# A dequantising adaLN block on one core: LoRA loaded in two parts, modulation computed as rows and turned

## The chip, the cores and the metric

One core of a Trainium2 chip. The metric is the device time of one launch in microseconds (us). The engines are TensorE (PE; PEld is its weight load), VectorE (DVE), ScalarE (ACT) and GpSimd (POOL); SyncE (SP) issues all DMA transfers here, and SPq is its queue of issues. Lower is better.

## The reference, cut to what matters

```python
mod = (silu(c) @ wmod).reshape(8, 6, 1, 512)       # c [8,512], wmod [512, 6*512]
sa, ca, ga, sb, cb, gb = (mod[:, i] for i in range(6))
ga, gb = sign(ga)*max(|ga|, .25), sign(gb)*max(|gb|, .25)
h = layernorm(x) * (1 + ca) + sa                   # x [8, 256, 512]
q, k, v = (lin_lora(h, dequant(codes_attn[i]), A[i], B[i]) for i in range(3))
x1 = h + lin_lora((q + k + v) / 3, dequant(codes_attn[3]), A[3], B[3])
d = lin_lora(silu(lin_lora(x1, gate)) * lin_lora(x1, up), down)   # all three from codes, width 1792
x = x + ga * (x1 + d)
h = layernorm(x) * (1 + cb) + sb
x = x + gb * (silu(h @ Wg.T) * (h @ Wu.T)) @ Wd.T                 # plain fp16 weights, width 1792
# dequant: NF4[codes] times one scale for each block of 64;  lin_lora: x W.T + (x A.T) B.T, rank 16
```

## The kernel before

The attention part is linear, so the kernel folds q+k+v and o into one 512x512 matrix before any token is touched. The four quarters u of the attention codes (each 128 partitions x 2048: q, k, v and the transposed o) are turned into weights by arithmetic: DVE clips the integers three times (`clip_a(u, f)`), ACT squares seven times (`square_a(u, i)`), DVE multiplies (`product_a(u, f)`, its f=0 form being `scaled_a(u)`, which applies the scales). PE then makes `prep_attn(u)`: the LoRA product of A and B (L1136, L1139) plus the three weight sums (`prep_sums`, L1148, L1151). ACT and DVE split the sums in a high and a low fp16 part (`attn_high`, `attn_low`), and `fold(u)` multiplies them into the folded matrix in banks 0 to 3.

LoRA operands: one tensor `lora` [128, 1472] is loaded (L275), DVE splits it in high and low fp16 (`lora_hi`, L906; `lora_lo`, L908), both are written to a DRAM scratch (L284, L286), and read back in pieces into the right partitions: six pieces for attention (`put_attn`), twelve for the MLP (`put_mlp`). Columns 0 to 511 belong to attention, 512 to 1471 to the MLP. `lora_raw`, `lora_hi` and `lora_lo` lie in the region where the normalised activations `hT` are later written, and that is why DVE waits for `lora_out` ahead of `ln_modulate(0, 0)`.

Modulation: six kinds n, in the order sa, ca, sb, cb, ga, gb, with weights `wm[n]` (1 MB each, `load_wmod(n)`). Kinds 0 and 1 are computed as columns (`mod_columns`, L1108: the weight is the stationary operand, 8 columns move, 16 products a kind); kinds 2 to 5 as rows for all batches (`mod_wide`, L1117: the 8 conditions are stationary in 40 columns, 512 columns move, 4 products a kind). An fp32 matmul shows as two instructions in the trace.

SP issues every transfer from one list, in order, and its waits stop all that stands behind them. Each engine runs its own list in order:

```python
            sp.wait_ge(lora_out, 64)      # SP, ahead of the six attention pieces
            dve.wait_ge(lora_out, 64)     # DVE, ahead of ln_modulate(0, 0)
            dve.wait_ge(modT_ready, 2)
            ln_modulate(0, 0)
            product_a(2, 0)
```

PE's list begins: `mod_columns(0)`, `mod_columns(1)`, wait for `put_attn`, `prep_attn(0)`, `mod_wide(2)`, `mod_wide(3)`, `ln_transpose(0)` (L1184), `prep_attn(1)`, `mod_wide(4)`, `mod_wide(5)`, `ln_transpose(1)`, `fold(0)`, `prep_attn(2)`, `fold(1)`, `prep_lora(3)`, `fold(2)`, `prep_sums(3)`. After some 80 us the token work begins, in which PE goes on to the end almost without a stop.

Of the kernel before, what the change touches and what calls it, by code (L numbers as in the profile page):

```python
# [5 lines left out]
P = 128  # L6
NB, SEQ, H, I, R = 8, 256, 512, 1792, 16
T = NB * SEQ
KT = H // P
MT = I // P  # L10
# [7 lines left out]
LW = 1472  # L18
# [5 lines left out]
LS = 16.0  # L24
# [24 lines left out]
def adaln_kernel(nc, x, cond, wmod, codes_a, scales_qkv, scales_o, codes_m, scales_m, lora, ffn_gu, ffn_d,  # L49
# [8 lines left out]
    with ctx:  # L58
# [8 lines left out]
        def sem(name):  # L67
            return ctx.enter_context(nc.semaphore(name))
# [51 lines left out]
        def sq_a(f, u):  # L120
# [10 lines left out]
              for reg, at in ((X1, 0), (X1, 8192), (HID, 16384), (HID, 24576), (DQ, 4 * MU * 4), (HID, 40960))]  # L131
# [19 lines left out]
                  [view(SR, 4096, f16, 2 * H), view(SR, 6144, f16, 2 * H)]]  # L151
        modB = view(DQ, MT * 2 * H * 2, f32, 2 * 2 * H).rearrange("p (s c n) -> p s c n", s=2, c=2)
        mod_rows2 = view(HID, 53248, f32, H)
        gate_rows = view(HID, 55296, f32, H)
# [23 lines left out]

        ident_ready, cond_in, cs_ready, lora_in, lora_clear, lora_split, lora_out, put_attn, put_mlp = map(
            sem, ["ident_ready", "cond_in", "cs_ready", "lora_in", "lora_clear", "lora_split", "lora_out",  # L180
                  "put_attn", "put_mlp"])
        scq_in, mod_done, row_done, modT_ready, clamp_step, gates_out = map(
            sem, ["scq_in", "mod_done", "row_done", "modT_ready", "clamp_step", "gates_out"])
        wide_ready, plus_ready, rows2_ready, rows2_out = map(
            sem, ["wide_ready", "plus_ready", "rows2_ready", "rows2_out"])
# [4 lines left out]
        tail_used, sq_half, half_used = map(sem, ["tail_used", "sq_half", "half_used"])  # L190
        sco_in = [sem("sco_in0"), sem("sco_in1")]
        codes_in = [sem("codes_in0"), sem("codes_in1")]
# [27 lines left out]

        LC, AT_TILES = 704, P * 704
        lora_row = [lora_dram[a, 0:AT_TILES].rearrange("(r q c) -> r q c", r=R, q=8) for a in range(2)]
# [7 lines left out]
        def _(sp):  # L230
# [34 lines left out]
            def load_scales_o(first, last):  # L265
                for h in range(2):
                    sp.dma_start(scO[64 * h:64 * h + 64, first:last].rearrange("p u n -> p (u n)"),
                                 scales_o[h:h + 1, first * H:last * H].partition_broadcast(64)
                                 .rearrange("p a n -> p (a n)")).then_inc(sco_in[int(first > 0)], 16)

# [3 lines left out]
            sp.dma_start(sc_q.rearrange("p t s -> p (t s)"), scales_qkv).then_inc(scq_in, 16)  # L274
            sp.dma_start(lora_raw, lora).then_inc(lora_in, 16)  # L275
            load_scales_o(0, 1)
            load_wmod(0)
            load_wmod(1)
            load_codes_a(1)
            load_scales_o(1, 4)  # L280

            sp.wait_ge(lora_split, 2)
            for a, src in ((0, lora_hi), (1, lora_lo)):
                sp.dma_start(lora_dram[a, 0:AT_TILES].rearrange("(p c) -> p c", c=LC), src[:, 0:LC])\  # L284
                    .then_inc(lora_out, 16)
                sp.dma_start(lora_dram[a, AT_TILES:AT_TILES + R * MT * 384].rearrange("(p n) -> p n", n=768),  # L286
                             src[0:112, LC:LW]).then_inc(lora_out, 16)
            load_codes_a(2)
            sp.wait_ge(lora_out, 64)
            sp.wait_ge(lora_clear, 3)  # L290
# [5 lines left out]
            load_x(1)  # L296
            for n in range(2, 4):
                load_wmod(n)
            load_codes_a(3)
            for n in range(4, 6):  # L300
                load_wmod(n)
            load_x(2)
            load_x(3)
            for g, (a, b) in enumerate(((0, 0), (1, 0), (0, 1))):
                part = slice(R * g, R * g + R)
                lora_piece(A_gu[part], a, 512, 128).then_inc(put_mlp, 16)
                lora_piece(B_dn[part], b, 640, 64).then_inc(put_mlp, 16)
                sp.dma_start(loraM[part, :, 0:256], lora_tiles[b][:, :, 0:256]).then_inc(put_mlp, 16)
                sp.dma_start(loraM[part, :, 256:384], lora_tiles[a][:, :, 256:384]).then_inc(put_mlp, 16)
# [125 lines left out]
        def _(pool):  # L435
# [41 lines left out]
            ln_normalise(1, 0)  # L477
            ln_normalise(1, 1)
            ln_low(1, 1, hT)
            ln_low(2, 2, hT)  # L480
# [40 lines left out]
        def _(act):  # L521
# [82 lines left out]
            for u in range(1, 4):  # L604
                for i in range(NS):
                    square_a(u, i)
# [114 lines left out]
        def _(dve):  # L721
# [29 lines left out]
            def scaled_a(u):  # L751
# [5 lines left out]
                if u >= 2:  # L757
# [3 lines left out]
                                         sc_q[:, u].unsqueeze(2).broadcast_to([P, 24, BLOCK]), ALU.add, ALU.mult)  # L761
                if u < 2:
                    dve.wait_ge(sco_in[u], 32)
# [108 lines left out]

            def mod_columns(g):
                dve.wait_ge(mod_done, 2 * g + 2)
                src = mod_bank[g][:, 0:8 * NB].rearrange("p (h c b) -> p h c b", h=2, b=NB)
                dst = modT[:, :, 8 * g:8 * g + 8].rearrange("p b (h c) -> p h c b", h=2)
                dve.tensor_copy(dst[:, 0], src[:, 0]).then_inc(modT_ready, 1)
                dve.tensor_scalar(dst[:, 1], src[:, 1], 1.0, None, ALU.add).then_inc(modT_ready, 1)

# [23 lines left out]
            for f in range(NF):  # L903
                clip_a(0, f)
            dve.wait_ge(lora_in, 16)
            dve.tensor_scalar(lora_hi, lora_raw, LS, None, ALU.mult).then_inc(lora_split, 1)  # L906
            dve.wait_ge(lora_split, 1)
            dve.scalar_tensor_tensor(lora_lo, lora_raw, LS, lora_hi, ALU.mult, ALU.subtract).then_inc(lora_split, 1)  # L908
            product_a(0, 0)
# [3 lines left out]
            product_a(0, 2)  # L913
            clip_a(1, 2)
            product_a(1, 0)
            clip_a(2, 0)
            ln_first(0)
            product_a(1, 1)
            clip_a(2, 1)
            mod_columns(0)  # L920
            product_a(1, 2)
            clip_a(2, 2)
            attn_low(0)
            mod_second()
            dve.wait_ge(lora_out, 64)
            dve.wait_ge(modT_ready, 2)
# [173 lines left out]
        def _(pe):  # L1100

            def mod_columns(n):

                pe.wait_ge(wmod_in[n], 16)
                for c in range(KT):
                    for k in range(KT):
                        at = (4 * (n % 2) + c) * NB
                        last = pe.matmul(mod_bank[n // 2][:, at:at + NB], wm[n][:, k, c * P:(c + 1) * P], csT[:, k],  # L1108
                                         start=(k == 0), stop=(k == 3))
                last.then_inc(mod_done, 1)  # L1110

# [87 lines left out]
            pe.wait_ge(cs_ready, 2)  # L1199
            mod_columns(0)  # L1200
            mod_columns(1)
            pe.wait_ge(put_attn, 96)
            prep_attn(0)
            mod_wide(2, mod_bank[1])
            mod_wide(3, mod_bank[1])
# [204 lines left out]
```

## Time and profile before

| | |
|---|---|
| median of 3 runs | 867.29 us (866.84 to 867.83) |
| profiled execution | 866.57 us, its span 864.7 us |
| PE busy in the span | 842.8 us (97%) |
| DVE, ACT, POOL busy | 464.5, 384.4, 236.2 us |
| DMA | 73.54 MB |

The span runs from the first to the last instruction; all times in rows count from its start. The granted TensorE clock is 1.000 as a mean over the span. The profiled execution is 0.72 us below the median.

### The profile page before, as it was taken

How to read it: one execution, taken by the hardware profiler on the slowest of the kernel's cores; microseconds unless marked ns; L12 is line 12 of the kernel's file. 1: busy time of each engine (PE TensorE's matmuls, PEld its weight loads, DVE VectorE, ACT ScalarE, POOL GpSimd, SP SyncE). 2: the span in 40 equal slices, each digit the busy share in tenths (PEclk: the TensorE clock that was granted, in tenths of full speed). 3: DMA queues.
4: the chain of work that ended last, by engine and by line, in shares of the span. 5: the costliest groups of instructions: out<-in, count | busy, mean ns of one | idle time of the engine just before them, and what ended most of it. 6: DMA issues, size and time to landing. Idle time of an engine off the chain costs nothing.

```text
span 864.7 us, 12103 instructions
## 1 busy us (share of the span) xinstructions
PE 842.8 (97%) x3938; PEld 392.5 (45%) x3938; DVE 464.5 (54%) x580; ACT 384.4 (44%) x459; POOL 236.2 (27%) x175
## 2 busy tenths in 40 slices
PE   4899999999999999999999999999999999999998
PEld 4434544444444444444444444444444444444443
DVE  5999857877777565577777168862121222122112
ACT  8897955777777000477777201123203303311320
POOL 2364813222222000222222224433303302311320
PEclk9999999999999999999999999999999999999999
DMA  8894022244433622122220526760120001002001
GB/s 305 336 233 122 1 74 72 69 105 103 98 93 86 159 98 84 38 74 73 74 72 11 209 57 140 150 152 0 30 85 8 1 36 36 0 12 61 0 0 49
DMA packets 57164, 73.54 MB, mean 85 GB/s; under 512 B 38160, under 2 KB 40080, under 8 KB 55600
## 3 DMA queue, kind: packets, MB, share of 16 engines
q1 hardware_dynamic: 57136, 73.18, 30.0%
q8 instruction: 16, 0.26, 0.1%
q14 instruction: 12, 0.10, 0.0%
HBM read 59.81 MB, written 4.96 MB: 75 GB/s over the span
## 4 chain that ended last, share of the span: by engine, by line
PE 92%; DMA 2%; ACT 2%; DVE 2%; SPq 1%; issue 1%; POOL 0%; POOLq 0%; DVEq 0%; ACTq 0%
PE bank L1329 22%; PE bank L1124 18%; PE bank L1125 18%; PE bank L1123 18%; PE lora_bank L1345 10%; PE bank L1117 2%; PE lora_bank L1148 1%; DMA lora_split<-hidden_region 1%; PE lora_bank L1193 1%; ACT scratch_region L576 1%; ACT dequant_region L539 1%; DMA weights_region<-gates 1%; DMA z_region<-in_codes_a 0%; PE bank L1184 0%; PE lora_bank L1151 0%
## 5 line engine op out<-in xcount | busy, mean ns | idle before, releaser
L466 POOL TENSOR_TENSOR hidden_region<-scratch_region,hidden_region 128x512 f32 x112 | 147.1, 1314 | 501.9 <-ACT hidden_region L595 501.9
L987 DVE SCALAR_TENSOR_TENSOR scratch_region<-bank,scratch_region 128x512 f32<-128x512 f32 x112 | 77.3, 691 | 234.8 <-PE bank L1329 146.1
L1329 PE MATMUL bank<-x_region,dequant_region 128*128 (+1 forms) x896 | 194.0, 379 | 0.0
L539 ACT ACTIVATE dequant_region<-dequant_region 128x1536 f32<-128x1536 f32 (+1 forms) x117 | 175.7, 1542 | 3.5 <-DVE dequant_region L741 1.4
L1123 PE MATMUL bank<-x_region,weights_region 128*128 128x512 f16 x448 | 169.8, 379 | 0.0
L1124 PE MATMUL bank<-x_region,weights_region 128*128 128x512 f16 x448 | 169.8, 379 | 0.0
L1125 PE MATMUL bank<-x_region,weights_region 128*128 128x512 f16 x448 | 169.8, 379 | 0.0
L595 ACT ACTIVATE hidden_region<-scratch_region 128x512 f32 (+1 forms) x112 | 70.4, 629 | 195.8 <-DVE scratch_region L987 195.8
L1329 PEld LDWEIGHTS bank<-x_region,dequant_region 128*128 x896 | 87.6, 98 | 105.8 <-issue 0.3
L1345 PE MATMUL lora_bank<-down_weights_region,hidden_region 128*128 128x512 f16 x448 | 97.5, 379 | 0.9 <-DVE weights_region L1079 0.9
L1123 PE MATMUL bank<-down_weights_region,hidden_region 128*128 128x512 f16 x224 | 84.9, 379 | 0.0
L1124 PE MATMUL bank<-down_weights_region,hidden_region 128*128 128x512 f16 x224 | 84.9, 379 | 0.0
L1125 PE MATMUL bank<-down_weights_region,hidden_region 128*128 128x512 f16 x224 | 84.9, 379 | 0.0
L727 DVE SCALAR_TENSOR_TENSOR dequant_region<-dequant_region 128x1536 f32<-128x1536 f32 x42 | 79.4, 1889 | 6.8 <-ACT dequant_region L539 6.7
L710 ACT ACTIVATE scratch_region<-bank 128x512 f32<-128x512 f32 x56 | 33.4, 596 | 90.1 <-PE bank L1329 90.1
L1345 PEld LDWEIGHTS lora_bank<-down_weights_region,hidden_region 128*128 128x128 f16 x448 | 43.8, 98 | 53.9 <-DVE weights_region L1079 1.3
L1124 PEld LDWEIGHTS bank<-x_region,weights_region 128*128 128x128 f16 x448 | 43.8, 98 | 52.9
L1125 PEld LDWEIGHTS bank<-x_region,weights_region 128*128 128x128 f16 x448 | 43.8, 98 | 52.8
L1123 PEld LDWEIGHTS bank<-x_region,weights_region 128*128 128x128 f16 x448 | 43.8, 98 | 51.3
L590 ACT ACTIVATE scratch_region<-bank 128x512 f32<-128x512 f32 x56 | 32.8, 586 | 75.9 <-issue 69.3
L1079 DVE SCALAR_TENSOR_TENSOR weights_region<-lora_bank,weights_region 128x512 f32<-128x512 f32 x16 | 11.1, 691 | 76.7 <-PE lora_bank L1345 65.3
L448 POOL TENSOR_TENSOR constants_region<-constants_region 128x2 f32<-128x2 f32 (+1 forms) x12 | 17.6, 1468 | 68.4 <-DVE constants_region L839 35.7
(136 smaller groups left out, 769.3 us busy)
## 6 DMA issues: line engine op xcount, KB each, us to landing
dequant_region<-in_scales_m SPq DMA_DIRECT2D x28, 384.0 KB, 5.3
z_region<-in_codes_m SPq DMA_DIRECT2D x9, 768.0 KB, 6.6
z_region<-in_x SPq DMA_DIRECT2D x8, 512.0 KB, 4.4
weights_region<-in_x SPq DMA_DIRECT2D x16, 256.0 KB, 2.6
dequant_region<-gates SPq DMA_DIRECT2D x16, 256.0 KB, 6.5
weights_region<-gates SPq DMA_DIRECT2D x16, 256.0 KB, 3.9
out<-weights_region SPq DMA_DIRECT2D x16, 256.0 KB, 2.0
down_weights_region<-in_codes_m SPq DMA_DIRECT2D x5, 768.0 KB, 6.3
```

The source lines that it names most:

```text
L466: pool.tensor_tensor(dst[:, 1], hidden_row[:, s], dst[:, 0], ALU.subtract).then_inc(hid_lo, 1)
L539: act.activation(dst, dst, ACT.Square, bias=bias, scale=scale).then_inc(sq_ready, 1)
L590: return act.activation(hidden_row[:, s], gate_bank[s], ACT.Silu, scale=1.0 / WS)
L595: act.activation(dst[:, 0], hidden_row[:, s], ACT.Copy).then_inc(hid_hi, 1)
L710: act.activation(hidden_row[:, s], gate_bank[s], ACT.Silu).then_inc(silu_done, 1)
L727: return dve.scalar_tensor_tensor(dst, sq, OFFSET[f], dst, ALU.add, ALU.mult)
L987: dve.scalar_tensor_tensor(hidden_row[:, s], up_bank[s], scale, hidden_row[:, s], ALU.mult, ALU.mult)\
L1123: pe.matmul(dst, lhs[0], rhs[0], start=first, stop=False)
L1124: pe.matmul(dst, lhs[0], rhs[1], start=False, stop=False)
L1125: return pe.matmul(dst, lhs[1], rhs[0], start=False, stop=end)
L1329: last = pe.matmul(bk.rearrange("p (t n) -> p t n", t=4), F_gu[:, 2 * i + s, g, k * P:(k + 1) * P], h2T[:, bass.ds(4 * tg, 4), a, k], star ...
L1345: last = pe.matmul(out_bank[j % 2], hid2[:, m, a, j * P:(j + 1) * P], F_d[:, m], start=(m == 0 and a == 0), stop=(m == MT - 1 and a == 1))
```

## The change

The LoRA tensor is loaded, split, and written out in two parts (columns 0 to 511, `LA` being 512, then 512 to 1471, the latter by four transfers, two of them of columns 512 to 703); the scales of o are loaded in three parts; `wmod` 2 is loaded ahead of codes 2. Kinds 0 and 1 are computed with `mod_wide` into one bank, copied by ACT to SBUF, and turned to columns by four PE transposes (`mod_turn`); `mod_wide(2)` stands ahead of the wait for the LoRA pieces. POOL waits for the last attention product ahead of `ln_low(1, 1)`.

```diff
 SP:
-            sp.dma_start(lora_raw, lora).then_inc(lora_in, 16)
+            sp.dma_start(lora_raw[:, 0:LA], lora[:, 0:LA]).then_inc(lora_in, 16)
             load_scales_o(0, 1)
             load_wmod(0)
             load_wmod(1)
             load_codes_a(1)
-            load_scales_o(1, 4)
+            load_scales_o(1, 2)
             sp.wait_ge(lora_split, 2)
             for a, src in ((0, lora_hi), (1, lora_lo)):
-                sp.dma_start(lora_dram[a, 0:AT_TILES].rearrange("(p c) -> p c", c=LC), src[:, 0:LC])\
+                sp.dma_start(lora_dram[a, 0:AT_TILES].rearrange("(p c) -> p c", c=LC)[:, 0:LA], src[:, 0:LA])\
                     .then_inc(lora_out, 16)
-                sp.dma_start(lora_dram[a, AT_TILES:AT_TILES + R * MT * 384].rearrange("(p n) -> p n", n=768),
-                             src[0:112, LC:LW]).then_inc(lora_out, 16)
+            load_wmod(2)
             load_codes_a(2)
-            sp.wait_ge(lora_out, 64)
+            sp.dma_start(lora_raw[:, LA:LW], lora[:, LA:LW]).then_inc(lora_more, 16)
+            sp.wait_ge(lora_out, 32)
             sp.wait_ge(lora_clear, 3)
...
             load_x(0)
             load_x(1)
-            for n in range(2, 4):
-                load_wmod(n)
+            load_wmod(3)
             load_codes_a(3)
             for n in range(4, 6):
                 load_wmod(n)
+            load_scales_o(2, 4)
             load_x(2)
             load_x(3)
+            sp.wait_ge(lora_split, 4)
+            for a, src in ((0, lora_hi), (1, lora_lo)):
+                sp.dma_start(lora_dram[a, 0:AT_TILES].rearrange("(p c) -> p c", c=LC)[:, LA:LC], src[:, LA:LC])\
+                    .then_inc(lora_out, 16)
+                sp.dma_start(lora_dram[a, AT_TILES:AT_TILES + R * MT * 384].rearrange("(p n) -> p n", n=768),
+                             src[0:112, LC:LW]).then_inc(lora_out, 16)
+            sp.wait_ge(lora_out, 96)
...
 POOL:
+            pool.wait_ge(sq_used, NF * 4)
             ln_low(1, 1, hT)
 ACT, ahead of square_a(1, 0):
+                        act.wait_ge(mod_done, 2)
+                        act.activation(mod_rows1[0:40], mod_bank[0][0:40, :], ACT.Copy).then_inc(rows1_ready, 1)
 DVE:
+            split_lora(slice(0, LA), 0)
             product_a(0, 0)
...
             clip_a(1, 2)
+            dve.wait_ge(lora_more, 16)
+            split_lora(slice(LA, LW), 2)
             product_a(1, 0)
...
             mod_second()
-            dve.wait_ge(lora_out, 64)
+            dve.wait_ge(lora_out, 96)
             dve.wait_ge(modT_ready, 2)
             ln_modulate(0, 0)
 PE:
+            def mod_turn():
+                pe.wait_ge(rows1_ready, 1)
+                for c in range(KT):
+                    last = pe.transpose(bank[2][:, 40 * c:40 * c + 40], mod_rows1[0:40, c * P:(c + 1) * P],
+                                        identF[0:40, 0:40])
+                last.then_inc(mod_turned, 1)
-            mod_columns(0)
-            mod_columns(1)
+            mod_wide(0, mod_bank[0])
+            mod_wide(1, mod_bank[0])
+            mod_wide(2, mod_bank[1])
+            mod_turn()
             pe.wait_ge(put_attn, 96)
             prep_attn(0)
-            mod_wide(2, mod_bank[1])
             mod_wide(3, mod_bank[1])
```

## Rows read from the trace of the kernel before

**Rows 1.** Chain that ended last, 0 to 80 us: start, us, what.

```profile
13.81 9.58 DMA lora_split<-hidden_region
36.54 6.99 PE bank L1117 x16
48.85 7.00 PE bank L1117 x16
59.54 1.76 DVE x_region L727
```

**Rows 2.** Timeline of PE: start, us, line, what, count, idle before and its releaser.

```profile
12.91 13.79 PE L1108 MATMUL bank<-constants_region,x_region 128*128 128x8 f32 x64 [12.91 <-DMA x_region<-in_wmod]
29.23 1.46 PE L1136 MATMUL lora_bank<-weights_region 128*128 128x512 f16 x3 [2.53 <-DMA weights_region<-lora_split]
30.91 4.76 PE L1148 MATMUL lora_bank<-x_region,constants_region 128*128 128x512 f32 x6
43.46 0.66 PE L1184 MATMUL lora_bank<-constants_region,z_region 128*128 128x128 f32 x4
45.25 2.74 PE L1148 MATMUL lora_bank<-x_region,constants_region 128*128 128x512 f32 x6
73.57 1.12 PE L1151 MATMUL lora_bank<-x_region,constants_region 128*128 128x512 f32 x2
79.17 0.38 PE L1123 MATMUL bank<-hidden_region 128*128 128x512 f16 x1
```

**Rows 3.** Timeline of DVE, the same columns.

```profile
9.82 0.91 DVE L906 TENSOR_SCALAR hidden_region<-hidden_region 128x1472 f16<-128x1472 f32 x1
10.77 1.69 DVE L908 SCALAR_TENSOR_TENSOR hidden_region<-hidden_region 128x1472 f16<-128x1472 f32 x1
12.70 1.76 DVE L759 SCALAR_TENSOR_TENSOR x_region<-dequant_region,constants_region 128x1536 f32<-128x1536 f32 x1 [0.24 <-ACT dequant_region L539]
18.47 1.23 DVE L741 TENSOR_SCALAR down_weights_region<-z_region 128x2048 f32<-128x2048 int32 x1 [3.41 <-DMA z_region<-in_codes_a]
26.81 1.76 DVE L759 SCALAR_TENSOR_TENSOR x_region<-down_weights_region,constants_region 128x1536 f32<-128x1536 f32 x1 [0.37 <-ACT down_weights_region L539]
31.38 0.69 DVE L845 BATCH_NORM_STATS2 constants_region<-z_region 128x6 f32<-128x512 f32 x1 [1.06 <-DMA z_region<-in_x]
43.57 0.74 DVE L882 TENSOR_SCALAR hidden_region<-bank,constants_region 40x512 f32<-40x512 f32 x1 [0.81 <-PE bank L1117]
44.70 0.99 DVE L869 TENSOR_SCALAR scratch_region<-lora_bank,constants_region 128x256 f32<-128x256 f32 x2 [0.39 <-PE bank L1184]
55.88 0.68 DVE L887 COPY hidden_region<-bank 40x512 f32<-40x512 f32 x1 [0.21 <-PE bank L1117]
```

**Rows 4.** Timeline of ACT, the same columns.

```profile
35.72 0.60 ACT L561 ACTIVATE hidden_region<-lora_bank 128x512 f16<-128x512 f32 x1 [1.74 <-PE lora_bank L1148]
46.63 1.06 ACT L584 ACTIVATE hidden_region<-scratch_region 128x1024 f16<-128x1024 f32 x1 [0.46 <-DVE scratch_region L869]
```

**Rows 5.** DMA in stretches: from:to, us, clock, busy share, GB/s.

```profile
17.00:21.00 4.00, 1.00 0.97 234
21.00:24.00 3.00, 1.00 1.07 429
29.00:47.00 18.00, 1.00 0.99 395
```

**Rows 6.** Codes 2, issued at 14.29 us: from issue to landing.

```profile
DMA to landing us min/median/max: 11.7/11.7/11.7
```

**Rows 7.** x of batch 3, issued at 31.5 us: from issue to landing.

```profile
DMA to landing us min/median/max: 22.2/22.2/22.2
```

**Rows 8.** Timeline of POOL: the first normalised tile, then `ln_low(1, 1)`.

```profile
38.10 3.94 POOL L455 TENSOR_SCALAR z_region<-z_region,constants_region 128x512 f32<-128x512 f32 x1
70.56 2.41 POOL L461 TENSOR_TENSOR hidden_region<-scratch_region,hidden_region 128x1024 f16<-128x1024 f32 x1 [3.59 <-ACT hidden_region L584]
```

**Rows 9.** Line 772 of DVE, its parts of 512: ns min, median, max, first and last start.

```profile
L772 DVE SCALAR_TENSOR_TENSOR x_region<-down_weights_region,x_region x4: 677/678/2608, 69.1 to 70.9; 128x512 f32<-128x512 f32 x4
```

More of the change, by code:

```diff
@@ L152, in adaln_kernel @@
         modB = view(DQ, MT * 2 * H * 2, f32, 2 * 2 * H).rearrange("p (s c n) -> p s c n", s=2, c=2)
+        mod_rows1 = view(HID, 55296, f32, H)
         mod_rows2 = view(HID, 53248, f32, H)
@@ L176, in ln_bank @@
             return bank[6:8]
-        ident_ready, cond_in, cs_ready, lora_in, lora_clear, lora_split, lora_out, put_attn, put_mlp = map(
-            sem, ["ident_ready", "cond_in", "cs_ready", "lora_in", "lora_clear", "lora_split", "lora_out",
+        ident_ready, cond_in, cs_ready, lora_in, lora_more, lora_clear, lora_split, lora_out, put_attn, put_mlp = map(
+            sem, ["ident_ready", "cond_in", "cs_ready", "lora_in", "lora_more", "lora_clear", "lora_split", "lora_out",
                   "put_attn", "put_mlp"])
@@ L183, in adaln_kernel @@
             sem, ["scq_in", "mod_done", "row_done", "modT_ready", "clamp_step", "gates_out"])
+        rows1_ready, mod_turned = sem("rows1_ready"), sem("mod_turned")
         wide_ready, plus_ready, rows2_ready, rows2_out = map(
@@ L190, in adaln_kernel @@
         tail_used, sq_half, half_used = map(sem, ["tail_used", "sq_half", "half_used"])
-        sco_in = [sem("sco_in0"), sem("sco_in1")]
+        sco_in = [sem(f"sco_in{n}") for n in range(3)]
         codes_in = [sem("codes_in0"), sem("codes_in1")]
@@ L217, in wait @@
             eng.wait_ge(s, value)
-        LC, AT_TILES = 704, P * 704
+        LA, LC, AT_TILES = 512, 704, P * 704
         lora_row = [lora_dram[a, 0:AT_TILES].rearrange("(r q c) -> r q c", r=R, q=8) for a in range(2)]
@@ L268, in load_scales_o @@
                                  scales_o[h:h + 1, first * H:last * H].partition_broadcast(64)
-                                 .rearrange("p a n -> p (a n)")).then_inc(sco_in[int(first > 0)], 16)
+                                 .rearrange("p a n -> p (a n)")).then_inc(sco_in[first], 16)
             sp.dma_start(csT.rearrange("p k b -> p (k b)"), cond).then_inc(cond_in, 16)
@@ L605, in _ @@
                 for i in range(NS):
+                    if (u, i) == (1, 0):
+                        act.wait_ge(mod_done, 2)
+                        act.activation(mod_rows1[0:40], mod_bank[0][0:40, :], ACT.Copy).then_inc(rows1_ready, 1)
                     square_a(u, i)
@@ L761, in scaled_a @@
                                          sc_q[:, u].unsqueeze(2).broadcast_to([P, 24, BLOCK]), ALU.add, ALU.mult)
-                if u < 2:
+                if u < 3:
                     dve.wait_ge(sco_in[u], 32)
@@ L871, in ln_modulate, with mod_columns @@
                 last.then_inc(ln_mod, 1)
[L873 to L878, printed above, removed]
+            def mod_columns():
+                dve.wait_ge(mod_turned, 1)
+                src = bank[2][:, 0:4 * 40].rearrange("p (c b) -> p c b", b=40)
+                dst = modT[:, :, 0:8].rearrange("p b (h c) -> p h c b", h=2)
+                dve.tensor_copy(dst[:, 0], src[:, :, 0:NB]).then_inc(modT_ready, 1)
+                dve.tensor_scalar(dst[:, 1], src[:, :, 32:32 + NB], 1.0, None, ALU.add).then_inc(modT_ready, 1)
             def mod_second():
@@ L904, in _, with split_lora @@
                 clip_a(0, f)
+            def split_lora(part, done):
+                dve.tensor_scalar(lora_hi[:, part], lora_raw[:, part], LS, None, ALU.mult).then_inc(lora_split, 1)
+                dve.wait_ge(lora_split, done + 1)
+                dve.scalar_tensor_tensor(lora_lo[:, part], lora_raw[:, part], LS, lora_hi[:, part],
+                                         ALU.mult, ALU.subtract).then_inc(lora_split, 1)
             dve.wait_ge(lora_in, 16)
-            dve.tensor_scalar(lora_hi, lora_raw, LS, None, ALU.mult).then_inc(lora_split, 1)
-            dve.wait_ge(lora_split, 1)
-            dve.scalar_tensor_tensor(lora_lo, lora_raw, LS, lora_hi, ALU.mult, ALU.subtract).then_inc(lora_split, 1)
+            split_lora(slice(0, LA), 0)
             product_a(0, 0)
@@ L919, in _ @@
             clip_a(2, 1)
-            mod_columns(0)
+            mod_columns()
             product_a(1, 2)
@@ L1100, in _ @@
         def _(pe):
-            def mod_columns(n):
-                pe.wait_ge(wmod_in[n], 16)
+            def mod_turn():
+                pe.wait_ge(rows1_ready, 1)
                 for c in range(KT):
[L1106 to L1110, printed above, removed]
+                    last = pe.transpose(bank[2][:, 40 * c:40 * c + 40], mod_rows1[0:40, c * P:(c + 1) * P],
+                                        identF[0:40, 0:40])
+                last.then_inc(mod_turned, 1)
             def mod_wide(n, bk):
@@ L1199, in _ @@
             pe.wait_ge(cs_ready, 2)
-            mod_columns(0)
-            mod_columns(1)
+            mod_wide(0, mod_bank[0])
+            mod_wide(1, mod_bank[0])
+            mod_wide(2, mod_bank[1])
+            mod_turn()
             pe.wait_ge(put_attn, 96)
             prep_attn(0)
-            mod_wide(2, mod_bank[1])
             mod_wide(3, mod_bank[1])
```

## The prediction, made before the changed kernel was run

> **What bounds the kernel now.** I read the busy shares first: PE is busy 97% of the span, and its token work, from 79 us on [rows 2], holds no step that the change touches. So a gain or a loss can only be a shift of that start. Next I read the chain that ended last in the first 80 us [rows 1]. There the reader sees a chain by way of the LoRA write-out (9.58 us on its way), then PE's `prep_attn(0)` and its rows (6.99 us, again 7.00 us), then a DVE product at 59.54. The chain names one release for each step, though, and nearly tied ones matter here. So I read each engine's own list [rows 2 to 4] for idle time: the change can give back only that. DVE, from 18.47 to 59.54, waits 3.41, 0.37, 1.06, 0.81, 0.39 and 0.21 us, 6.25 in all, and works the rest. ACT waits 1.74 us at 35.72 and 0.46 at 46.63. Earlier LoRA pieces help PE by more than DVE can follow. DVE's list is the nearly tied bound, so I follow it through the change; the DMA stretches and landings [rows 5 to 7] date its new waits.
>
> **Part 1, the first loads.** 960 of 1472 LoRA columns (0.49 MB) no longer stand ahead of `wmod` 0, `wmod` 1 and codes 1. At some 0.39 MB/us (the stretch to 47) [rows 5] that is 1.3 us. `wmod` 0, at PE at 12.9 [rows 2], comes at 11.5, and codes 1, at DVE at 18.4 [rows 3], at 17.1. In the slow stretch from 17 to 21 us [rows 5] scales of o and LoRA writes crossed at 234 GB/s; there are 1.09 MB of these before, 0.39 after. They end by 15.7 + 0.39/0.234 = 17.4. Codes 2 land 11.7 us after 14.29, at 26.0 [rows 6], 2 us after the fast stretch ended: I take 1.9 us from moved to landed. The attention write-out is then seen at 19.3 instead of 13.81 + 9.58 = 23.4 [rows 1].
>
> **Part 2, the six pieces.** Behind it now stand `wmod` 2, codes 2 and the second LoRA load, 2.59 MB at 0.429: to 23.4 us, landed 25.3. The pieces (0.39 MB of short rows, priced like the slow stretch, 1.7 us) are moved by 25.1 and landed at 27.0. Before, PE got them at 29.2 [rows 2].
>
> **Part 3, PE's rows in place of columns.** 64 instructions of 8 columns took 13.79 us [rows 2]. Now 24 instructions of 512 columns. The row pace is 6.99/16 = 0.44 us [rows 1]. The level of the clock shows in six L1148 instructions, 4.76 us at 30.91 and 2.74 at 45.25 [rows 2]: about 0.85 against 0.43 apiece. PE had started at 29.23 after 2.53 us idle at the lower of its two levels (1.2 GHz) and the chain is back at the higher pace by about 35, so 5.8 us. Kinds 0 and 1 then start at 11.5, do 6.8 instructions by 17.3, and the other 9.2 take 4.0: done at 21.3. Kind 2, whose weight lands at 17.4 + 1.05/0.429 + 1.9 = 21.7, ends at 25.2. The four 40-column transposes have no row; four 128-column ones take 0.66 [rows 2], nothing is the other bound. I take 0.5: they end at 25.7, inside the wait for pieces until 27.0, so they cost nothing here, 0.5 if that cover is gone. `prep_attn(0)` at the upper level takes about 4.3 us, to 31.3, where before it ended at 36.5.
>
> **Part 4, ACT.** It must wait ahead of `square_a(1, 0)` for PE's 21.3, and copies for 0.6 us (as L561) [rows 4]: 22.0. Three squares of 1.8 make 27.4, where before DVE was released for `product_a(1, 0)` at 26.81 [rows 3]. The pieces' gain returns at `attn_high(0)`, where the 1.74 us wait [rows 4] goes: PE has long finished.
>
> **Part 5, DVE up to the wait.** The first split gets shorter (0.91 and 1.69 us for 1472 columns) [rows 3], but this gives nothing: the product at 12.70 was released by ACT [rows 3]. Clips and products then run from codes 1 at 17.1 to 25.2 without a stop. Then the second split: its load is there at 25.3, its 960 columns cost (0.85 + 1.70) x 960/1472 = 1.65 us, to 27.0. ACT's 27.5 sets `product_a(1, 0)`: +0.7 us. The wait of 1.06 for x goes, as x lands at 29.7: -0.4 at 31. `mod_second` loses its 0.81 us wait, because kind 3 (weight landed at 32.3) is done at 36. It ends at 43.1. `mod_columns` reads as many elements as before: no change.
>
> **Part 6, the new wait: what is late next.** `dve.wait_ge(lora_out, 96)` stands directly behind. Ahead of this second write-out SP's queue holds, from 25.1: both x (1.05 MB, to 27.8), `wmod` 3 (30.4), codes 3 (33.1), `wmod` 4 and 5 (38.4) at 0.395 MB/us [rows 5], scales (0.26 MB at 0.234: 39.5), x 2 and 3 (42.2), and then its own 0.44 MB at 0.234: 44.1. With 1.9 to land: 46.0. Lower bound: all 7.39 MB at 0.395 from 23.4, so 42.1, landed at 44.0. Upper bound: x 3 landed at 53.7 (31.5 + 22.2) [rows 7], 6.8 us past the end of the fast stretch at 47; with that lag 50.9. I take 46.0, because that row had short pieces following it and this write-out has none. Queued behind DVE's wait are `ln_modulate(0, 0)` and `product_a(2, 0)`; ACT waits for the first in `ln_high(0, 0)`, having got there at 44.6. The old start was 44.70 [rows 3]: DVE is 1.35 us later.
>
> The write-out of columns 512 to 703 has rows of 384 bytes. The Trainium skill ("DMA: Bandwidth & Descriptors", Specifications) says that transfers below 512 B miss line rate, being read, modified and written. That speaks against the change; priced like the slow stretch they are 0.1 MB, 0.4 us, and at a tenth of that speed the wait would be 4 us longer. No row here separates such writes.
>
> **Part 7, PE's clock in the middle.** PE has no work from 36 until POOL has two tiles of x normalised. POOL's first took 3.94 us [rows 8] beside DVE's two-input products, and nothing relieves it, so `ln_transpose(0)` starts near 42.4. Idle time of 2.53 us preceded the lower level at 29.23; here it is 6. From 43.5 (L1184) to the end of the rows at 55.85 [rows 1, 2] PE took 12.3 us. With 5.8 us at the lower level half of that is lost: 2.9. It ends at 42.4 + 15.2 = 57.6, 1.75 later than before; DVE, 1.35 later, waits for it. With the clock staying up it would be 54.7, and DVE's 0.21 us at 55.88 goes. The Trainium skill ("TensorE: Matmul & The Clock Gate", Part 1) says that an idle array returns to 1.2 GHz; by it the case is the one I take.
>
> **Part 8, POOL and SP.** The last 512-column part of `product_a(3, 2)` took 2608 ns against 677 [rows 9], while `ln_low(1, 1)` ran from 70.56 [rows 8]. The new wait parts them. DVE saves 1.93 us, but PE came to L1151 only at 73.6 [rows 2], and its chain lost some 0.17 there; bounds 0 and 1.93, I take 0.17. `ln_low(1, 1)` ends at about 74 + 1.6; PE first needs it at 79.2 [rows 2], a cover of 3.6 us. Queued behind it is `ln_low(2, 2)`, not due until 82. SP's second wait holds twelve pieces, x 4, x 5 and MLP codes back to 46, all needed more than 25 us later.
>
> **Sum**, against the profiled 866.57 us: +1.75 (Part 7, in which the +1.35 is hidden) - 0.17 = +1.6, so 868.2; that execution is 0.72 below the median, hence 868.9. With the clock up: +1.35 - 0.21 - 0.17 = +1.0, 868.3.
>
> **Rivals.**
> *A. DVE runs through (faster).* The write-out lands before 43.1 and PE's transposes are ready. Of 6.25 us of waits remain 2.1 (codes 1) and 0.5 (ACT); the moved split takes 1.65: -2.0, with Part 8 -2.2: 865.1. It decides if the write-out lands before 43.1 and POOL delivers 1.5 us earlier. For it: the displayed chain does begin at the write-out. Against: the 7.4 MB ahead. Chance 0.18.
> *B. Hidden, capped by POOL.* Landed by 43.6, start of `ln_modulate` at 43.6: -1.1, with Part 8 -1.3: 866.0. Chance 0.12.
> *C. The write-out lags* as x 3 did: up to 50.9, +6.2 - 0.4 = +5.8, 873.1; its middle 870.6. For it: the 22.2 us [rows 7]. Against: nothing short follows it. Chance 0.16.
> *D. The first rows stay at the lower level*: 16 x 0.86 = 13.8, done at 25.3, ACT 4 us later, `ln_modulate` at 47.1: +2.4 - 0.4, 869.3. For it: 40 stationary columns use a third of the array; against: L1117 kept 0.44 apiece for 7 us. Chance 0.07.
>
> **Numbers.** The forecast has 0.47, with 867.7 to 870.0 as its own range. A measurement of this kernel can tell about 0.2%, 1.7 us, from no change: 865.6 to 869.0. Faster: A and a little of B, 0.21. Slower: half of the forecast, C, D, 0.44. The same: 0.35. The range 864.8 to 871.2 leaves out the long half of C and the tail of A.
>
> **What would show it.** Right: DVE idle about 3 us ahead of the counterpart of L869, released by `lora_split<-hidden_region`; L1117 starting near 11.5 and 0.85 apart at first; no ACT wait at the first L561; the four 512 parts alike at 680 ns; PE idle some 6 us before its first transposes, then twofold durations. Wrong: that wait absent or over 5 us, PE at the upper level at 42, or `mod_rows1` later than 22.5.

## The result and the profile after

| | before | changed |
|---|---|---|
| median of 10 runs | 866.79 us (866.00 to 867.83) | 870.62 us (868.75 to 872.07 without one disturbed run) |
| ratio | | 1.0043, 95% interval 1.0034 to 1.0052 |
| span of the profiled execution | 864.7 us | 867.9 us |
| granted clock, mean | 1.000 | 0.994 |

The change costs 3.7 us (2.9 to 4.5). One of its ten runs took 997 us at a clock of 0.85 and is left out of the ratio. PE's token work starts at 82.73 instead of 79.17 [rows 2], 3.56 us later, and the span is 3.2 us longer: the loss is complete before the token work begins. The two mean clocks can't be set against each other: the record of the granted clock reads 1.00 from 29 to 35 us in the kernel before, although the six L1148 there take 4.76 us against 2.74 later [rows 2]. For that stretch I go by the durations.

PE in the changed kernel (timeline: start, us, line, what, count, idle before and its releaser). L1136 is `mod_wide`, L1127 `mod_turn`, L1155 and L1167 are `prep_attn`, L1203 the transposes of x, L1142 at 82.73 the token work:

```profile
11.63 8.89 PE L1136 MATMUL bank<-x_region,constants_region 128*40 128x512 f32 x16 [11.63 <-DMA x_region<-in_wmod]
24.32 0.44 PE L1127 MATMUL bank<-constants_region,hidden_region 40*128 40x40 f32 x4
28.28 0.82 PE L1155 MATMUL lora_bank<-weights_region 128*128 128x512 f16 x3 [3.52 <-DMA weights_region<-lora_split]
...
41.81 0.66 PE L1203 MATMUL lora_bank<-constants_region,z_region 128*128 128x128 f32 x4 [3.81 <-POOL z_region L465]
42.78 1.48 PE L1155 MATMUL lora_bank<-weights_region 128*128 128x512 f16 x3
44.48 3.55 PE L1167 MATMUL lora_bank<-x_region,constants_region 128*128 128x512 f32 x6
52.29 3.60 PE L1136 MATMUL bank<-hidden_region,constants_region 128*40 128x512 f32 x8
63.63 4.29 PE L1167 MATMUL lora_bank<-x_region,constants_region 128*128 128x512 f32 x6 [3.04 <-DVE x_region L742]
82.73 0.38 PE L1142 MATMUL bank<-hidden_region 128*128 128x512 f16 x1
```

The head of PE's list is early, as it was meant to be: rows from 11.63, pieces at 28.28 instead of 29.23. The fence ends with the two things that count. At 63.63 PE has been idle 3.04 us for a DVE product, and the six instructions then take 4.29 us where 2.74 is the usual. The same place in the kernel before has a third of that gap:

```profile
61.34 2.84 PE L1148 MATMUL lora_bank<-x_region,constants_region 128*128 128x512 f32 x6 [1.03 <-DVE x_region L727]
```

DVE (timeline). L756 are clips, L774 and L742 products, L884 is `ln_modulate(0, 0)`, L921 and L923 the splits, L902 the gates:

```profile
12.71 1.76 DVE L774 SCALAR_TENSOR_TENSOR x_region<-dequant_region,constants_region 128x1536 f32<-128x1536 f32 x1 [1.74 <-ACT dequant_region L551]
16.75 1.23 DVE L756 TENSOR_SCALAR down_weights_region<-z_region 128x2048 f32<-128x2048 int32 x1 [1.68 <-DMA z_region<-in_codes_a]
25.27 0.66 DVE L921 TENSOR_SCALAR hidden_region<-hidden_region 128x960 f16<-128x960 f32 x1 [0.33 <-DMA hidden_region<-in_lora]
25.96 1.16 DVE L923 SCALAR_TENSOR_TENSOR hidden_region<-hidden_region 128x960 f16<-128x960 f32 x1
27.04 1.75 DVE L774 SCALAR_TENSOR_TENSOR x_region<-down_weights_region,constants_region 128x1536 f32<-128x1536 f32 x1
41.65 0.73 DVE L897 TENSOR_SCALAR hidden_region<-bank,constants_region 40x512 f32<-40x512 f32 x1
47.28 0.99 DVE L884 TENSOR_SCALAR scratch_region<-lora_bank,constants_region 128x256 f32<-128x256 f32 x2 [4.90 <-DMA lora_split<-hidden_region]
58.17 0.67 DVE L902 COPY hidden_region<-bank 40x512 f32<-40x512 f32 x1
61.82 2.35 DVE L742 SCALAR_TENSOR_TENSOR x_region<-dequant_region,x_region 128x1536 f32<-128x1536 f32 x2
```

DVE is ahead until 42.4. Its `mod_second` starts at 41.65, 1.92 us earlier than in [rows 3]. Then it stands still for 4.90 us, released by `lora_split<-hidden_region`, the second write-out. It starts `ln_modulate(0, 0)` at 47.28 instead of 44.70 and from there works without a stop, so the product that PE needs comes at 61.82 instead of 59.54 [rows 1].

The write-out was issued long before. SP issued the last of its four transfers at 36.1 us; from issue to landing (the minimum, median and maximum of its one transfer):

```profile
DMA to landing us min/median/max: 11.2/11.2/11.2
```

And the DMA in stretches (from:to, us, clock, busy share, GB/s):

```profile
24.00:28.00 4.00, 1.00 1.17 152
30.00:34.00 4.00, 0.69 1.03 429
34.00:40.00 6.00, 1.00 1.01 415
40.00:42.00 2.00, 1.00 1.02 220
46.00:48.00 2.00, 0.97 0.20 68
```

The queue was never empty until then. The stretch in which the six pieces crossed, 24 to 28 us, ran at 152 GB/s, and another slow one began at 40 with the scales. After 46 the DMA share falls to 0.20: from 46 to 47 us 136 GB/s still moved, from 47 on nothing, and the write-out landed at 47.3.

### The profile page after: what moved, and what is told of

Read it like the earlier page. It is cut to its first block, busy times and chain, and to the rows that moved or that the text cites. A ratio compares the mean times of both kernels' runs of the same rounds, so it can differ in the third digit from the quotient of the medians.

```text
span 867.9 us, 12025 instructions
## 1 busy us (share of the span) xinstructions
PE 840.5 (97%) x3894; PEld 382.0 (44%) x3894; DVE 462.1 (53%) x582; ACT 385.0 (44%) x460; POOL 236.7 (27%) x175
## 4 chain that ended last, share of the span: by engine, by line
PE 89%; ACT 3%; DVE 3%; DMA 2%; SPq 2%; issue 1%; POOL 0%; POOLq 0%; DVEq 0%; ACTq 0%
PE bank L1349 22%; PE bank L1142 18%; PE bank L1143 18%; PE bank L1144 18%; PE lora_bank L1365 10%; ACT dequant_region L551 2%; DMA lora_split<-hidden_region 1%; PE lora_bank L1167 1%; DVE x_region L742 1%; PE lora_bank L1212 1%; ACT scratch_region L588 1%; SPq L309 1%; DMA weights_region<-gates 0%; DMA z_region<-in_codes_a 0%; PE bank L1203 0%
## 5 line engine op out<-in xcount | busy, mean ns | idle before, releaser
L1142 PE MATMUL bank<-x_region,weights_region 128*128 128x512 f16 x448 | 169.8, 379 | 0.0
L1142 PE MATMUL bank<-down_weights_region,hidden_region 128*128 128x512 f16 x224 | 84.9, 379 | 0.0
L742 DVE SCALAR_TENSOR_TENSOR dequant_region<-dequant_region 128x1536 f32<-128x1536 f32 x42 | 79.2, 1886 | 6.9 <-ACT dequant_region L551 6.8
L1142 PEld LDWEIGHTS bank<-x_region,weights_region 128*128 128x128 f16 x448 | 43.8, 98 | 51.3
```

The source lines that it names most:

```text
L742: return dve.scalar_tensor_tensor(dst, sq, OFFSET[f], dst, ALU.add, ALU.mult)
L1142: pe.matmul(dst, lhs[0], rhs[0], start=first, stop=False)
```

## The experiments

Each comparison has its own runs of the kernel before, on the same chip: median 866.86 for the four `a`, 866.95 for the four `b`, 866.75 for the three `d`, 867.09 for `e1`. Ratios are to these, with 95% intervals; the changed kernel's is 1.0043. Rows of a run come from one of its executions; for a1, a2, a3, b4 and d1 that one is among the shortest of the run.

**a1: the second write-out ahead of x 2 and x 3.** The four write-outs, with their wait, stand in front of the two loads.

```diff
                 load_wmod(n)
             load_scales_o(2, 4)
-            load_x(2)
-            load_x(3)
             sp.wait_ge(lora_split, 4)
...
+            load_x(2)
+            load_x(3)
             sp.wait_ge(lora_out, 96)
```

> The changed kernel with the second LoRA write-out issued ahead of x 2 and x 3 (1.05 MB). Theory W (VectorE's wait for the write-out costs the time, and the bytes queued ahead of it set when it ends): it lands 2.5 to 3 us earlier, near 44.5 instead of 47.2, ln_modulate(0, 0) starts there, PE's idle time ahead of prep_sums(2) shrinks from 3.0 us to near 1 and its matmuls stay at the upper clock level, so 3 to 4 us less in all: 867. Rival S (the 384-byte rows of the write-out are what is slow, wherever it stands): landing moves by less than 1 us, the time stays at 870. Rival P (the rows and the turn on PE cost the time): 870.

866.97 us, 1.0006 (0.9997 to 1.0015). DVE's wait falls from 4.90 to 2.04 us and PE's later one to 1.03:

```profile
44.89 0.99 DVE L884 TENSOR_SCALAR scratch_region<-lora_bank,constants_region 128x256 f32<-128x256 f32 x2 [2.04 <-DMA lora_split<-hidden_region]
```

```profile
61.66 2.84 PE L1167 MATMUL lora_bank<-x_region,constants_region 128*128 128x512 f32 x6 [1.03 <-DVE x_region L742]
```

A megabyte moved in one queue takes away the whole loss. That a write of 0.44 MB is due at all, or that PE makes rows, is not what costs.

**a2: the second write-out ahead of `wmod` 4.**

```diff
             load_codes_a(3)
+            sp.wait_ge(lora_split, 4)
+            for a, src in ((0, lora_hi), (1, lora_lo)):
...
             for n in range(4, 6):
                 load_wmod(n)
```

> The changed kernel with the second write-out issued ahead of wmod 4 (3.4 MB less ahead of it). Theory W: it lands before 40, the wait is gone, ln_modulate(0, 0) is set by PE's transposes behind GpSimd's two tiles near 43, DVE is 1.5 us earlier than in the kernel before, the time is 864.5 to 866, faster than before. Rival S: still a wait of some us, 868 to 870. Rival P: 870, with the wait gone from the trace.

866.08 us, 0.9995 (0.9986 to 1.0004): the same as before. The wait is gone; DVE is now released by PE's transposes, which wait for GpSimd:

```profile
43.23 0.99 DVE L884 TENSOR_SCALAR scratch_region<-lora_bank,constants_region 128x256 f32<-128x256 f32 x2 [0.67 <-PE bank L1203]
```

In its profile the token work starts 1.64 us earlier than before, at 77.53, and the span is 862.8. Its runs lie from 864.56 to 868.07, so the median keeps little of that. Theory W's landing is borne out, its time only by the lower runs.

**a3: no rows of 384 bytes.** The two writes of columns 512 to 703 are left out; the MLP pieces `A_gu` and `B_dn` read columns of the first part instead, so the MLP's LoRA is computed from other numbers.

```diff
             for a, src in ((0, lora_hi), (1, lora_lo)):
-                sp.dma_start(lora_dram[a, 0:AT_TILES].rearrange("(p c) -> p c", c=LC)[:, LA:LC], src[:, LA:LC])\
-                    .then_inc(lora_out, 16)
...
-            sp.wait_ge(lora_out, 96)
+            sp.wait_ge(lora_out, 64)
...
-                lora_piece(A_gu[part], a, 512, 128).then_inc(put_mlp, 16)
-                lora_piece(B_dn[part], b, 640, 64).then_inc(put_mlp, 16)
+                lora_piece(A_gu[part], a, 0, 128).then_inc(put_mlp, 16)
+                lora_piece(B_dn[part], b, 128, 64).then_inc(put_mlp, 16)
```

> The changed kernel without the two writes of columns 512 to 703 (rows of 384 bytes); the MLP pieces of A and B that would read them read columns of the first part instead, so this part of LoRA is computed from other numbers. Theory W: 0.1 MB less in the queue, landing 0.3 to 0.6 us earlier, the time 869 to 870.5. Rival S: landing 2 us or more earlier, the time 867 to 868.

869.90 us, 1.0040 (1.0027 to 1.0053). `ln_modulate(0, 0)` starts at 46.94, 0.34 us earlier:

```profile
46.94 1.00 DVE L882 TENSOR_SCALAR scratch_region<-lora_bank,constants_region 128x256 f32<-128x256 f32 x2 [3.79 <-DMA lora_split<-hidden_region]
```

The 0.34 us are what the 0.1 MB of short rows take at 0.3 MB/us. They are also no more than the spread of one DMA program: with the short rows in place, b1 starts `ln_modulate(0, 0)` at 47.57 and b3 at 47.25. Rival S, which wanted 2 us or more, falls.

**a4: the wait on ScalarE.** The first write over the LoRA tiles is ScalarE's `ln_high(0, 0)`; the wait goes there.

```diff
             mod_second()
-            dve.wait_ge(lora_out, 96)
             dve.wait_ge(modT_ready, 2)
...
                     if i == 4 and u == 2:
+                        act.wait_ge(lora_out, 96)
                         ln_high(0, 0)
```

> The changed kernel with the wait for the write-out moved from VectorE (ahead of ln_modulate(0, 0)) to ScalarE (ahead of ln_high(0, 0), the first write over the LoRA tiles). The landing stays near 47.2. Theory W: VectorE starts ln_modulate at 43 when the transposes are there; ScalarE starts at 47.3, 0.7 us later than in the kernel before instead of 2.6; the time is 866 to 867.5, equal to the kernel before. Rival (ScalarE's squares are just as tight as VectorE's list): ScalarE's 4.9 us idle time stays and 2 us of it reach the end, 869 to 870.

867.74 us, 1.0009 (1.0000 to 1.0018): by the medians about a fifth of the loss is left. DVE starts at 43.28. ScalarE waits 2.76 us for the same landing, then DVE waits 1.41 us for its square:

```profile
47.10 1.06 ACT L596 ACTIVATE hidden_region<-scratch_region 128x1024 f16<-128x1024 f32 x1 [2.76 <-DMA lora_split<-hidden_region]
```

```profile
49.99 2.73 DVE L743 SCALAR_TENSOR_TENSOR x_region<-down_weights_region,x_region 128x2048 f32<-128x2048 f32 x1 [1.41 <-ACT down_weights_region L551]
```

The landing has not moved, only who waits for it. ScalarE's list has almost enough room.

**b1: PE kept busy ahead of `prep_sums(2)`.** The LoRA product of quarter 2 is computed three times more in the same banks and overwritten.

```diff
+            pe.wait_ge(attn_lo, 4)
+            for _ in range(3):
+                for m in range(3):
+                    pe.matmul(qkv_bank, B_at[:, m * H + 2 * P:m * H + 3 * P], A_at[:, m * H:(m + 1) * H],
+                              start=(m == 0), stop=(m == 2))
+                pe.matmul(wo_bank, A_at[:, 3 * H + 2 * P:3 * H + 3 * P], B_at[:, 3 * H:4 * H],
+                          start=True, stop=True)
             prep_attn(2)
```

> The changed kernel with 12 further 512-column matmuls (2.6 us at the upper level) on PE ahead of prep_sums(2), where it sits idle for 3.0 us: the LoRA product of that quarter is computed three times more and overwritten. Theory C (the idle time makes PE start prep_sums(2) at the lower clock level, which costs 1.5 us on the path): L1167 there takes 2.8 us instead of 4.3, the time is 1.2 to 1.6 us less, 869. Rival (the lower level there is off the path, or the level falls for another reason): 870.6 as the changed kernel.

868.86 us, 1.0026 (1.0016 to 1.0036), against 1.0043 without: 1.5 us (0.3 to 2.6) given back by matmuls whose results nobody uses. DVE's wait is still 4.71 us; PE goes from the added work into the sums:

```profile
63.92 2.84 PE L1167 MATMUL lora_bank<-x_region,constants_region 128*128 128x512 f32 x6 [0.45 <-DVE x_region L742]
```

Granted clock from 60 to 70 us (stretch, us, PE busy, clock, DMA share, GB/s), first the changed kernel, then b1:

```profile
60.00:70.00 10.00, 6.96 (x18) 0.83 0.99 266
```

```profile
60.00:70.00 10.00, 9.55 (x37) 1.00 0.96 263
```

PE begins the sums 0.3 us later than in the changed kernel and ends them 1.2 us earlier. Its token work starts at 81.57, 1.16 us earlier than in the changed kernel. The second part of the loss is the clock's.

**b2: GpSimd's wait alone**, in the kernel before (`pool.wait_ge(sq_used, NF * 4)` ahead of `ln_low(1, 1, hT)`).

> The kernel before with GpSimd's wait ahead of ln_low(1, 1) alone. The last 512 part of the products takes 0.68 us instead of 2.61. My prediction's term: 0.17 us less on the path, so 866.6, not to be told from 866.8. Rival (VectorE's 1.93 us are on the path): 865.

866.82 us, 0.9998 (0.9989 to 1.0007). The part that took 2608 ns takes 679, and the time stays:

```profile
L773 DVE SCALAR_TENSOR_TENSOR x_region<-down_weights_region,x_region x4: 677/678/679, 69.2 to 71.0; 128x512 f32<-128x512 f32 x4
```

**b3: the changed kernel without GpSimd's wait.**

```diff
-            pool.wait_ge(sq_used, NF * 4)
             ln_low(1, 1, hT)
```

> The changed kernel without GpSimd's wait. Same term: 0.2 us more, 870.8. Rival: GpSimd's wait itself delays the token work, then this is 1 us or more faster than the changed kernel; or VectorE's blocked part is on the path now, then 1 us or more slower, 872.

870.13 us, 1.0037 (1.0023 to 1.0051): not to be told from 1.0043. The expected 0.2 us are below what these runs can tell, and this run doesn't test the term either. DVE's four parts take 684 to 686 ns without the wait too: GpSimd's `ln_low(1, 1)` starts only at 74.51, behind the start of the last of them at 74.3. In the changed kernel the two no longer hold each other up, with the wait or without it.

**b4: a2, a4 and b1 together.** Its edit is theirs, line for line.

> The changed kernel with the second write-out ahead of wmod 4, the wait for it on ScalarE, and PE kept busy ahead of prep_sums(2). By theories W and C: as a2_writeout_before_wmod4 or up to 1 us below it, 864 to 865.5. Rival: the added matmuls delay prep_sums(2), as its idle time has gone with the wait: then above a2 by up to 1.5 us.

867.68 us, 1.0006 (0.9997 to 1.0015), 1.6 us above a2, where I expected 864 to 865.5. The rival holds: the idle time that the added matmuls were to fill has shrunk to 1.03 us, and they delay the sums, which start at 61.63 against 59.88 in a2.

**d1: a2 with kinds 0 and 1 as columns again.** `mod_columns(0)`, `mod_columns(1)`, `mod_wide(2)` on PE; copy, turn and their waits removed.

```diff
-            mod_wide(0, mod_bank[0])
-            mod_wide(1, mod_bank[0])
+            mod_columns(0)
+            mod_columns(1)
             mod_wide(2, mod_bank[1])
-            mod_turn()
```

> a2_writeout_before_wmod4 with kinds 0 and 1 computed as columns again (64 instructions, 13.8 us), no copy on ScalarE and no turn. Theory R (the rows matter once the write-out is out of the way): columns end at 25.4, kind 2 starts there at the lower level, prep_attn(0) ends near 37 to 39 instead of 34.4, attn_high(0) on ScalarE is 3 to 5 us late, and 2 to 3 us of it reach the token work: 868 to 869. Rival (the rows and the turn only fill PE's idle time): 866, as a2.

867.91 us, 1.0016 (1.0007 to 1.0025), 1.8 us above a2. The size came out, my mechanism did not: `attn_high(0)` is only 0.3 us later than in a2 and `ln_modulate(0, 0)` starts at 43.27, as there (43.23). The loss in the profile comes after it:

```profile
47.13 2.24 DVE L778 SCALAR_TENSOR_TENSOR x_region<-dequant_region,down_weights_region 128x512 f32<-128x512 f32 x1 [0.30 <-DMA down_weights_region<-in_scales_o]
```

```profile
46.55 2.27 POOL L471 TENSOR_TENSOR hidden_region<-scratch_region,hidden_region 128x1024 f16<-128x1024 f32 x1 [3.08 <-ACT hidden_region L596]
```

DVE waits 0.30 us for scales while GpSimd's `ln_low(0, 0)`, begun at 46.55, is under way, and DVE's product then takes 2.24 us instead of 0.68. In a2 the product starts without a gap, and the same GpSimd instruction takes 8.71 us. The sums start at 61.55 against 59.88 in a2. So d1 does not show what the rows are worth. Whether this fell so in all of its runs, one profile cannot say.

d1 shows one more thing. Kind 2 follows the columns without a gap, and its eight instructions still take 5.87 us where 3.63 is the usual:

```profile
25.63 5.87 PE L1143 MATMUL bank<-hidden_region,constants_region 128*40 128x512 f32 x8
```

So twofold durations behind the columns need no idle time. My prediction had put those at 29.23 beside the 2.53 us of idle time ahead of them.

**d2: rows and turn alone**, in the kernel before (`mod_wide(0)`, `mod_wide(1)`, `mod_turn()` in place of the columns; LoRA and loads untouched).

> The kernel before with kinds 0 and 1 as rows and turned, nothing else changed. PE still has to wait for the LoRA pieces until 29.2, so the rows give nothing: ScalarE's wait for PE delays product_a(1, 0) by up to 1.1 us, taken up again by VectorE's waits for x and for kind 3: 866.8 to 867.6. Rival (the rows alone bring a gain): below 866.

865.93 us, 0.9992 (0.9983 to 1.0001): 0.7 us lower, at the edge of what can be told. I expected nothing. PE still waits for the pieces (6.97 us idle), but it ends `prep_attn(0)` at 35.9 instead of 36.5 and DVE's waits absorb ScalarE's later start. The 0.6 us stay: `ln_modulate(0, 0)` starts at 44.09 instead of 44.70, and the token work at 78.57 instead of 79.17.

**d3: a2 with the second split in DVE's gap.** The second LoRA part is loaded behind `wmod` 0 and split ahead of `clip_a(1, 0)`; `wmod` 1 is loaded behind codes 1.

```diff
             load_wmod(0)
-            load_wmod(1)
+            sp.dma_start(lora_raw[:, LA:LW], lora[:, LA:LW]).then_inc(lora_more, 16)
             load_codes_a(1)
+            load_wmod(1)
...
             product_a(0, 0)
+            dve.wait_ge(lora_more, 16)
+            split_lora(slice(LA, LW), 2)
             clip_a(1, 0)
```

> a2_writeout_before_wmod4 with the second LoRA part loaded directly behind wmod 0 and split in VectorE's idle time ahead of clip_a(1, 0); wmod 1 behind codes 1. Theory D (VectorE's list, idle for only 1.4 us from 17 us to the product that releases prep_sums(2), is what bounds the start of the token work): 1.65 us of work leave it, of which ScalarE's squares let 0.6 us through at product_a(1, 0), and the x loads hold the rest: 864.6 to 865.8 against 866.1. Rival (codes 1 come later, and VectorE loses that much): 866.5 to 867.5.

867.40 us, 1.0009 (1.0000 to 1.0018): 1.2 us above a2 by the ratios, and my theory D fell. The 1.65 us left DVE's list, but as idle time:

```profile
27.69 1.76 DVE L774 SCALAR_TENSOR_TENSOR x_region<-down_weights_region,constants_region 128x1536 f32<-128x1536 f32 x1 [2.75 <-ACT down_weights_region L551]
44.58 1.00 DVE L884 TENSOR_SCALAR scratch_region<-lora_bank,constants_region 128x256 f32<-128x256 f32 x2 [1.54 <-PE bank L1203]
57.36 0.68 DVE L902 COPY hidden_region<-bank 40x512 f32<-40x512 f32 x1 [1.81 <-PE bank L1136]
```

`wmod` 1 comes later, so ScalarE's copy waits longer (1.80 us); GpSimd starts on its normalised tiles at 37.73 instead of 37.25; and PE, idle for 5.62 us ahead of its transposes, runs the next sums at the lower level (L1167 3.54 us), so that the gates are late by 1.81.

**e1: the changed kernel with its DMA part undone** (d2 with GpSimd's wait).

> The changed kernel with its DMA part undone: kinds 0 and 1 as rows, GpSimd's wait, but LoRA loaded, split and written out in one part, ahead of everything as in the kernel before. Theory W: 865.7 to 866.1, as d2_before_with_rows or 0.1 to 0.2 us below it, so 4.5 to 5 us below the changed kernel; the whole loss is the DMA part's. Rival (GpSimd's wait collides with the rows): 867 or more.

866.25 us, 0.9990 (0.9981 to 0.9999): 0.9 us (0.1 to 1.6) faster than the kernel before and 4.6 us faster than the changed one. With the LoRA transfers in one part, early in the queue, nothing of the loss is left. Its profiled execution does not show where the gain over before comes from (the sums start at 61.80, later than the 61.34 of before), so this rests on the times.

## Why the prediction was right, and where not

I forecast 868.9 us, 1.6 above the kernel before by the three runs known then, and slower as the likeliest sign. Measured is 870.62: slower, and in the stated range, but above the 867.7 to 870.0 that I gave the forecast itself, and the loss of 3.7 us is over twice what I forecast. That the write-out would be late and that DVE would wait for it was right. The +1.75 us of the sum was not: it belonged to a path that was never the last, and what took its place came partly from a step I had not followed. Point by point:

- *Parts 1 and 2.* `wmod` 0 at 11.63 (11.5), codes 1 at 16.75 (17.1), SP past its first wait at 18.3 (19.3). The pieces came at 28.28, not 27.0: I priced their 0.39 MB like the slow stretch, 234 GB/s, and the stretch in which they crossed ran at 152. This is the first mis-sized term.
- *Parts 3 and 4.* Kinds 0 and 1 ended at 20.5 (21.3), ScalarE's copy began at 20.56 (21.4). The turn took 0.44 us inside PE's wait, as forecast. ScalarE's wait of 1.74 us went.
- *Part 5.* Split at 25.27 (25.3), product at 27.04 (27.5), end of `mod_second` 42.4 (43.1).
- *Part 6, the decisive step.* The wait was there, released by the write-out, and nothing else. It lasted 4.90 us, not 3, and just missed the 5 that I had named as a sign of being wrong. It ended at 47.28, not 46.0, and two wrong sizes partly cancel in that. The queue had moved its bytes between 46 and 47, not at 44.1: the pieces were through only near 28 instead of 25.1, and the loads behind them ran at 415 to 429 GB/s, faster than my 395. The landing then came at most 1.3 us behind the last bytes, where I had taken 1.9 from [rows 6]. a1 and a2 show that its place in the queue sets the time, a3 that the short rows do not. So the warning of the Trainium skill ("DMA: Bandwidth & Descriptors", Specifications, transfers below 512 B) does not decide here: 0.34 us in a3, no more than the spread between executions.
- *Part 7, the step that failed.* I put the lower clock level at 42 and let the gates come at 57.6. The level did fall there (L1155 1.48 us, L1167 3.55), but the transposes came at 41.8, 1.7 us were lost, not 2.9, and PE ended its rows at 55.9, as before. PE's idle time ahead of them was 3.81 us, not 6, as kind 3 ended at 38.0. DVE came to the gates only at 58.2, so this low stretch cost nothing. What I did not follow was the next gap: DVE's lateness left PE idle for 3.04 us ahead of `prep_sums(2)`, where the kernel before had 1.03, and there the lower level was on the path: L1167 4.29 us. b1 prices it at 1.5 us, the profile at 1.45 (4.29 against the 2.84 us with the level up). My 2.9 for one low stretch was too large as well: the first rows lost 1.9 us (8.89 against 16 x 0.44), the stretch at 42 lost 1.7.
- *Part 8.* b2 bears out that GpSimd's wait is worth nothing that can be told, though it takes 1.93 us off a DVE instruction. Its profile does show the small term: from the start of `prep_sums(3)` to PE's last transposes ahead of the token work 7.12 us pass, 7.30 in the kernel before. The changed kernel has 7.12 too, but so has b3 without the wait, so there it is not the wait that takes the 0.17 us off.

The sum as measured: +2.28 at the DVE product (+2.58 at `ln_modulate`, less the 0.21 us at the gates and small shifts), +1.45 for the clock, -0.17 because GpSimd and DVE no longer hold each other up: 3.56, which is the shift of the token work. Rival C was the nearest in time (870.6), but by another cause: the landing was 1.3 us later than forecast, not up to 4.9, so that the time came near C's is luck. Rival A's floor is untested; a2 came near B, a start at 43.2. The sign owes less to luck than the size: with the clock left out the forecast was still +1.0 us, by the same wait.

What stays open: why a2's median keeps 0.4 us of the 1.6 us that its profile shows, and where e1's 0.9 us arise. In a3's profile PE's gap ahead of the sums was 1.03 us and the level stayed up, because a longer low stretch from 42.6 had made PE's rows end at 57.8 instead of 55.9, so that PE worked on while it waited for the same product; its median is 869.9 nonetheless. The changed kernel's runs spread over 3.3 us, those of before over 1.8. The mean granted clock of the single runs goes with that: 0.995 in the changed kernel's shortest (868.75), 0.992 in its two longest (871.99 and 872.07). In a1 the three longest runs are the three at 0.994, the others have 0.996. So a low stretch more or less from run to run can account for much of the spread, though not for a2's, whose runs at 0.996 lie from 864.56 to 867.74. Where in the span those stretches lay was not shown.

## What to carry to other kernels

Where one queue issues all transfers, cutting a transfer in two puts its second half behind everything issued in between: find who waits for the whole, and put the second half ahead of the loads that are due later than that. When a wait is added, follow it past its first reader to the next idle gap of TensorE, since a gap that grows from 1 to 3 us can cost again by the clock: here 1.45 us on top of a delay of 2.28. A wait for a buffer to be free belongs on the engine that first writes there.

## What the runs showed of the hardware

Ahead of `prep_sums(2)` the granted clock fell after a PE gap of 3.04 us (the changed kernel, 0.50 from 64 to 66) and stayed at 1.00 after gaps of 1.03 us in before, a1, a2 and a3; with 12 added matmuls it stayed up too (b1). The length of the gap alone does not decide it. b3 fell after 2.90 us; d1, at the same place, stayed up after 2.66 us (2.84 us for the sums), and b4, ahead of its first transposes, after 3.14:

```profile
63.60 4.54 PE L1166 MATMUL lora_bank<-x_region,constants_region 128*128 128x512 f32 x6 [2.90 <-DVE x_region L741]
```

```profile
42.35 0.66 PE L1203 MATMUL lora_bank<-constants_region,z_region 128*128 128x128 f32 x4 [3.14 <-POOL z_region L465]
44.14 2.74 PE L1167 MATMUL lora_bank<-x_region,constants_region 128*128 128x512 f32 x6
```

The Trainium skill ("TensorE: Matmul & The Clock Gate", Part 1) says that the array falls back to 1.2 GHz when idle. The traces agree for the gap of 3.04 us, and show with the one of 3.14 us that it need not happen each time.

A gap of 0.30 us on DVE went with which engine was held up: the DVE product took 2.24 us and GpSimd's instruction 2.27 (d1), or 0.68 and 8.71 (a2). In a4 GpSimd's instruction, begun at 48.24, met a DVE gap of 1.41 us and took 2.33, and DVE's next product 2.73 instead of 2.28. The Trainium skill ("SBUF — State Buffer", SBUF: two separate sides) has the two engines share a port pair that whichever starts first holds for its whole instruction; these rows agree.

The stretch in which the pieces, with their rows of 512 bytes, crossed ran at 152 GB/s with the DMA share at 1.17, against 415 to 429 for stretches of whole weight rows in the same kernel.
